# Per-token weights spread from three bfloat16 parts instead of two f32r parts, in an mLSTM and MLP kernel; three mask waits moved within VectorE's tiles

## The diff under test

The spreading matrix and the weights by token are bfloat16 now, and the weights are three parts in rows 0 to 7, 32 to 39 and 64 to 71 of one tile of 72 rows. VectorE makes them with five operations on 8 rows (cast, subtract, two casts, subtract) where there were two (cast, subtract). The split stands behind "stack3" in tile 3, where it stood ahead of it. On VectorE alone, the steps "es0", "es1" and "es2" stand behind other steps of their tiles; TensorE's order within its tiles is as before.

```diff
--- before.py
+++ after.py
@@ -36,6 +36,7 @@
 HG = NH // NG
 assert HG == KC
 VW = DV + 2
+WE_ROWS = 72
 GW = HG * VW
 HID = 2048
 NJ = HID // P
@@ -81,7 +82,7 @@
 AFTER[0] = ["stack0"]
 AFTER[1] = ["stack1"]
 AFTER[2] = ["stack2", "stats"]
-AFTER[3] = ["wT", "stack3", "mean_var"]
+AFTER[3] = ["stack3", "wT", "mean_var"]
 AFTER[4] = ["wbc", "es0", "kturn0", "kturn1", "xn0"]
 AFTER[5] = ["o0", "kturn2", "kturn3", "kT", "turn00"]
 AFTER[6] = ["es1", "pv0", "turn01", "xn1"]
@@ -98,6 +99,9 @@
 
 
 DVE_AFTER = {j: list(steps) for j, steps in AFTER.items()}
+DVE_AFTER[4] = ["wbc", "kturn0", "kturn1", "es0"]
+DVE_AFTER[6] = ["pv0", "turn01", "es1"]
+DVE_AFTER[8] = ["pv1", "es2", "center0"]
 DVE_AFTER[10] = ["heads0", "pv2", "es3"]
 
 
@@ -143,7 +147,7 @@
 
 
 START = 1
-DVE_OWN = 74
+DVE_OWN = 77
 
 
 class Count:
@@ -193,7 +197,7 @@
 
         ident = sb("ident", [P, P], F32)
 
-        spread = sb("spread", [P, NG, P], F32R)
+        spread = sb("spread", [P, NG, P], BF16)
         diag = sb("diag", [P, NH], F32)
         own_head = sb("own_head", [P, GW], F32)
         restart = sb("restart", [NH, BLOCK], F32)
@@ -222,7 +226,7 @@
 
 
         xt = sb("xt", [P, KC, 2, BLOCK], F16)
-        we_r = sb("we_r", [GR, BLOCK], F32R)
+        we_parts = sb("we_parts", [WE_ROWS, BLOCK], BF16)
 
         pair_r = sb("pair_r", [P, NH, P], F16)
         pair_l = sb("pair_l", [P, BLOCK], F16)
@@ -279,6 +283,7 @@
         tg, lf, ip, bc, mm, wr = (at[n] for n in ("tg", "lf", "ip", "bc", "mm", "wr"))
         uu, aa = bc, ip
         we = at["tg"]
+        rest, middle = at["mm"], at["bc"].bitcast(BF16)[:, 0:BLOCK]
         uhl = at["uhl"].bitcast(F16)[:, 0:BLOCK]
         a_hi = at["lf"].bitcast(F16)[:, 0:BLOCK]
         state = at["state"].rearrange("p (g n) -> p g n", g=NG)
@@ -486,12 +491,12 @@
 
             link(g.memset(w_gates[:, :, GR:G_LOW], 0.0))
             link(g.memset(w_gates[:, :, G_LOW + GR:P], 0.0))
-            link(g.memset(spread[:, :, :].bitcast(F32), 0.0))
+            link(g.memset(spread[:, :, :], 0.0))
             spread4 = spread[:, :, :].rearrange("p g (h d) -> p g h d", h=HG)
-            for f in (0, 32):
-                link(g.affine_select(out=spread4, in_=spread4.bitcast(F32), compare_op=ALU.not_equal, fill=1.0,
+            for f in (0, 32, 64):
+                link(g.affine_select(out=spread4, in_=spread4, compare_op=ALU.not_equal, fill=1.0,
                                      base=-f, pattern=[[-HG, NG], [-1, HG], [0, DQ]], channel_multiplier=1))
-            link(g.memset(we_r[:, :].bitcast(F32), 0.0))
+            link(g.memset(we_parts[:, :], 0.0))
             link(g.memset(diag[:, :], 0.0))
             for f in (0, 32):
                 link(g.affine_select(out=diag[:, :], in_=diag[:, :], compare_op=ALU.not_equal, fill=1.0, base=-f,
@@ -994,9 +999,14 @@
                         elif step == "wT":
 
                             dve.wait_ge(we_ready, i + 1)
-                            own.step(d.tensor_copy(we_r[0:NH, :], we[0:NH, :]))
+                            own.step(d.tensor_copy(we_parts[0:NH, :], we[0:NH, :]))
                             own.settle(dve, i)
-                            d.tensor_tensor(we_r[32:32 + NH, :], we[0:NH, :], we_r[0:NH, :].bitcast(F32),
+                            own.step(d.tensor_tensor(rest[0:NH, :], we[0:NH, :], we_parts[0:NH, :], ALU.subtract))
+                            own.settle(dve, i)
+                            own.step(d.tensor_copy(middle[0:NH, :], rest[0:NH, :]))
+                            own.step(d.tensor_copy(we_parts[32:32 + NH, :], rest[0:NH, :]))
+                            own.settle(dve, i)
+                            d.tensor_tensor(we_parts[64:64 + NH, :], rest[0:NH, :], middle[0:NH, :],
                                             ALU.subtract).then_inc(we_split, 1)
                         elif step == "mean_var":
 
@@ -1250,8 +1260,8 @@
 
                             pe.wait_ge(we_split, i + 1)
                             for g in range(NG):
-                                mm_ = t.matmul(bank(step)[:, g * BLOCK:(g + 1) * BLOCK], spread[0:GR, g, :],
-                                               we_r[:, :], start=True, stop=True)
+                                mm_ = t.matmul(bank(step)[:, g * BLOCK:(g + 1) * BLOCK], spread[0:WE_ROWS, g, :],
+                                               we_parts[:, :], start=True, stop=True)
                             mm_.then_inc(work_full, 1)
                         elif step.startswith("es"):
                             c, g = k // 2, k % 2
```

## What the kernel has to compute

```python
xn = _layernorm(x, axis=-1)
x = x + _L0_attn_ref(xn, Wq, Wk, Wv, Wog, Wig, big, Wfg, bfg, gamma, Wout) + _L0_ffn_ref(xn, w_gate, w_up, w_down)

# _mlstm_scan, one token (8 heads, DQ = 32, DV = 64)
f_log = jax.nn.log_sigmoid(f_t)
m_new = jnp.maximum(f_log + m, i_t)
F = jnp.exp(f_log + m - m_new)
I = jnp.exp(i_t - m_new)
C_new = F[..., None, None] * C + (I[..., None] * k_t)[..., :, None] * v_t[..., None, :]
n_new = F[..., None] * n + I[..., None] * k_t
h_num = jnp.einsum('bhd,bhdv->bhv', qs, C_new)
...
# _L0_ffn_ref
return jnp.einsum('bsh,dh->bsd', silu(gate) * up, w_down)
```

## Where the time went without the edit

| What | Value |
|---|---|
| median of 3 runs (lowest, highest) | 3109.54 us (3109.21, 3110.54) |
| profiled execution, its time | 3110.59 us |
| its span | 3108.9 us |
| busy share: PE, PE weight load, DVE, ACT, POOL | 98%, 71%, 75%, 36%, 25% |
| granted TensorE clock, mean | 0.998 |
| first and last start of "wbc" (L1253) | 106.6 and 3037.8 us, so 94.55 us a block |
| start to start, f16 matmuls of 256 and of 512 columns | 0.11 and 0.215 us |

### Profiler output for the unedited kernel

One profiled execution on the slowest core, in us unless ns is written; L12 is line 12 of the kernel. 1 busy time (PEld: TensorE's weight loads), 2 busy tenths in 40 slices (PEclk: granted clock), 3 DMA queues, 4 the chain that ended last, 5 costly groups with the idle time before them and its releaser, 6 DMA issues.

```text
span 3108.9 us, 62468 instructions
## 1 busy us (share of the span) xinstructions
PE 3047.3 (98%) x22090; PEld 2194.9 (71%) x22090; DVE 2347.1 (75%) x5913; ACT 1113.4 (36%) x2160; POOL 781.7 (25%) x1121
## 2 busy tenths in 40 slices
PE   4999999999999999999999999999999999999999
PEld 2677777777777777777777777777777777777776
DVE  7877777777777777777777777777777777777777
ACT  6333333333323333333333333333233333333332
POOL 4222222222222222222222222222222222222222
PEclk9999999999999999999999999999999999999999
DMA  5000000000000000000000000000000000000000
GB/s 224 8 14 13 13 7 7 13 13 13 13 0 13 13 13 13 7 7 13 13 13 13 7 7 13 13 13 13 0 13 13 13 13 7 7 13 13 13 13 7
DMA packets 20334, 51.09 MB, mean 16 GB/s; under 512 B 1506, under 2 KB 1634, under 8 KB 18274
## 3 DMA queue, kind: packets, MB, share of 16 engines
q1 hardware_dynamic: 20322, 50.95, 4.4%
HBM read 34.16 MB, written 16.78 MB: 16 GB/s over the span
## 4 chain that ended last, share of the span: by engine, by line
issue 73%; POOL 22%; PE 2%; DVE 1%; POOLq 1%; ACT 1%; DMA 0%; SPq 0%; DVEq 0%; ACTq 0%
POOL arena L555 9%; POOL pair_r L545 4%; POOL small L574 3%; POOL arena L565 2%; POOL begun L562 1%; POOL small L462 1%; DVE amax L757 1%; PE work L1154 0%; POOLq L554 0%; DMA arena<-w_v_dram 0%; POOL small L464 0%; POOL small L467 0%; POOL small L460 0%; PE work L1119 0%; ACT weights L611 0%
## 5 line engine op out<-in xcount | busy, mean ns | idle before, releaser
L1117 PE MATMUL work<-xt,weights 128*128 128x256 f16 x4608 | 1256.0, 273 | 0.0
L1119 PE MATMUL work<-xt,weights 128*128 128x256 f16 x4608 | 1256.0, 273 | 0.0
L1118 PE MATMUL work<-xt,weights 128*128 128x256 f16 x4608 | 1255.9, 273 | 0.0
L555 POOL TENSOR_TENSOR arena<-arena 128x256 f16<-128x256 f32 x512 | 359.5, 702 | 1628.2 <-ACT arena L689 1628.2
L689 ACT ACTIVATE arena<-arena 128x256 f16<-128x256 f32 x512 | 213.3, 417 | 1057.8 <-DVE arena L983 1057.8
L1117 PEld LDWEIGHTS work<-xt,weights 128*128 128x128 f16 x4608 | 478.5, 104 | 69.2
L1118 PEld LDWEIGHTS work<-xt,weights 128*128 128x128 f16 x4608 | 450.9, 98 | 69.7
L1119 PEld LDWEIGHTS work<-xt,weights 128*128 128x128 f16 x4608 | 450.8, 98 | 52.3
L1117 PE MATMUL acc<-weights,arena 128*128 128x512 f16 x1024 | 388.1, 379 | 0.5 <-POOL arena L555 0.5
L1118 PE MATMUL acc<-weights,arena 128*128 128x512 f16 x1024 | 388.1, 379 | 0.0
L1119 PE MATMUL acc<-weights,arena 128*128 128x512 f16 x1024 | 388.1, 379 | 0.0
(11 more groups left out here) (212 smaller groups left out, 4150.7 us busy)
## 6 DMA issues: line engine op xcount, KB each, us to landing
arena<-x_dram SPq DMA_DIRECT2D x33, 512.0 KB, 3.4
out_dram<-arena SPq DMA_DIRECT2D x32, 512.0 KB, 2.8
weights<-w_g_dram SPq DMA_DIRECT2D x4, 1024.0 KB, 13.2
weights<-w_u_dram SPq DMA_DIRECT2D x4, 1024.0 KB, 20.4
arena<-w_d_dram SPq DMA_DIRECT2D x4, 1024.0 KB, 27.2
arena<-w_qk_dram SPq DMA_DIRECT2D x1, 1024.0 KB, 6.3
arena<-w_v_dram SPq DMA_DIRECT2D x1, 1024.0 KB, 8.3
weights<-w_o_dram SPq DMA_DIRECT2D x1, 1024.0 KB, 25.4
```

The costliest lines, as they stand in the source:

```text
L555: g.tensor_tensor(hh[:, j % HB, 1, :], tt[:, j % 2, :], hh[:, j % HB, 0, :], ALU.subtract).then_inc(h_ready, 1)
L1117: t.matmul(dst, w[0], a[0], start=first, stop=False, skip_group_check=True)
L1118: t.matmul(dst, w[0], a[1], start=False, stop=False, skip_group_check=True)
L1119: return t.matmul(dst, w[1], a[0], start=False, stop=last, skip_group_check=True)
```

## Expected

TensorE, busy 98% of the span, was taken to bound the kernel: 27 us lost to the late split, net of the cheaper spread, less 2 us for the moved masks, gave 3134 us, range 3116 to 3143 us.

## On the chip

Run time went up by 0.83%.

The changed kernel took 3135.44 us (median; 3134.45 to 3136.40), the kernel before 3109.38 us on the same runs: a ratio of 1.0083, with a 95% interval of 1.0067 to 1.0099. It is 26 us slower. The profiled execution's span went from 3108.9 to 3134.7 us, at a granted TensorE clock of 0.997 where it was 0.998.

The account below looks back on a forecast made before the run.

Parts of the forecast that it names:

- TensorE bounds the kernel, so only its own sequence counts: In the loop TensorE is busy 98% of the span, so time changes only by its own sequence, 32 times.
- The spread itself gets 0.31 us cheaper a block: From last down matmul to exponent matmul, bfloat16 takes about 0.43 us instead of 0.74, 10 us in all.
- The late split costs 0.85 us a block net of that, 27 us: Behind the last stack, VectorE's parts come late; the exponent matmul starts at about 1054.6 instead of 1053.74, in 32 blocks.
- Moved mask waits take away at most part of an 8.7 us wait; 2 us: Moved mask products fill VectorE's idle time off the path, shortening at best TensorE's wait for head scaling; 2 us off.
- VectorE doesn't reach the split earlier because of anything moved later: VectorE starts each block behind the same ScalarE chain, so later moves don't bring it earlier to the split; no gain.
- The way to the other side, 3091 us if the split ran in time: VectorE reaches tile 3 earlier or stack copies avoid GpSimd: 10 us and up to 8.7 us gained; chance of faster 0.10.

## Looking back

### Why the prediction was right, and which of its terms were off

The change makes the kernel slower, 3135.4 us against 3109.4, because in each of the 32 blocks TensorE stands still for 1.34 us (3.1 us in the first) before it can spread the weights by token: VectorE makes the three bfloat16 parts behind the last stack of the tile, and the parts are ready 1.8 us after the stack. That this is the cause was shown by putting the split back ahead of the stack, with all else as changed: 3110.5 us, 25 us less. The forecast was 3134 us, with 3116 to 3143 as range.

- **TensorE bounds the kernel, so only its own sequence counts.** Right. Matched matmul by matmul, the two traces differ at two places of a block only: +1.19 us around the spread and -0.46 us around the transposes of the heads. With 1.7 us more in the first block these give 25.4 of the 25.8 us between the spans.
- **The spread itself gets 0.31 us cheaper a block.** Right: with the split in time, 0.44 us from the last down matmul to the exponent matmul, where the f32r spread has 0.74 us. In the changed kernel 0.21 us of it still show behind the wait: from the first spread matmul to the exponent matmul are 0.22 us (1064.22 to 1064.44) instead of 0.43 us.
- **The late split costs 0.85 us a block net of that, 27 us.** The mechanism is right, the term too small: it is 1.19 us (1.93 instead of 0.74), 38 us, and 1.7 us more in the first block. The stack took 2.07 us instead of 1.96 and started 0.11 us later behind the operation before it, and the five operations took 1.81 us instead of 1.70. The order of the two pieces of work and the length of the split both count: the old two-operation split put behind the stack, alone, made the kernel 7.6 us slower (3117.9 us), 0.30 us a block at the spread.
- **Moved mask waits take away at most part of an 8.7 us wait; 2 us.** Undersized: this was the step that missed. Moved alone in the kernel before, they gave 3096.4 us, 13.9 us less. That TensorE doesn't wait for the mask products themselves was right; but VectorE's head scaling stands behind them on the same engine. VectorE's idle time before the mask products fell from 187.2 to 23.7 us, and though other waits of VectorE grew (one from 31.9 to 90.3 us), the head scaling ends 2.3 us before TensorE asks for it, where it was 0.26 us late. And that wait was worth more than the profile's 8.7 us: 0.46 us a block, from 1.10 to 0.65 us between the matmuls around it, 15 us in all. With the mask waits put back into the changed kernel it took 3153.5 us.
- **VectorE doesn't reach the split earlier because of anything moved later.** Right: TensorE's wait for the split is 44.5 us with the masks moved and 44.6 us without.
- **The way to the other side, 3091 us if the split ran in time.** No run made VectorE reach the split earlier or took the stack copies away from GpSimd. With the split put ahead of the stack it did run in time, but the kernel took 3110.5 us, as the score matmuls, which need the stack, then started 0.44 us a block later than in the kernel before.

So the total was near by luck, because two misses cancel: about 40 instead of 27 us of loss, and 14 to 18 instead of 2 us of gain.

Why the head wait costs more than its entry: the profile counts the entry from the recorded end of the down matmul ahead (1090.18 + 0.38 = 1090.56) to the start of the transposes (1090.81), 0.25 us. Where nothing is waited for, the transposes start 0.21 us behind the start of that matmul (1100.87 to 1101.08), 0.17 us before its recorded end. These 0.17 us are lost too and stand in no entry; another 0.03 us lie between the transposes and the next tile (0.47 instead of 0.44 us). Two other waits behind a 512-column matmul show the same: the 1.34 us before the bfloat16 spread go with 1.49 us of lost time (1.93 instead of 0.44 us from down to exponent matmul), and the 0.58 us before the scores with 0.74 us (0.96 instead of 0.22 us from exponent matmul to scores). The f32r spread is different: without a wait it starts 0.31 us behind the down matmul, and with 0.27 us of wait only 0.30 us were lost. What happened in the 0.46 us: the scaling ended at 1090.66, 0.26 us after the transposes could have started, and they started 0.15 us after its end, of which 0.03 us lie between the start of their weight load (1090.78) and their own; how much of the 0.15 us the late weight load is to blame for was not tested. The Trainium skill, TensorE: Matmul & The Clock Gate, section "Step-by-step: what each phase is for", says that TensorE pulls weight loads ahead of matmuls in flight. The rows without a wait agree: the weight load starts at 1100.87 together with the down matmul, 0.21 us before its own.

### What to carry to other kernels

Put the end of a producer's new work on the consumer's timeline before choosing its place: here an operation chain of 1.8 us behind a stack of 2.1 us ended 1.3 us after TensorE wanted it, ahead of the stack it ended in time. When a change bundles several moves, run the one that is off the path in your own reading alone: here it gained 13.9 us where 2 were forecast, while the rest of the change lost 43 (3153.5 us with the mask waits put back). And measure what a wait of TensorE costs as the distance between the starts of the matmuls around it, with and without the wait: in three of the four waits compared here, the entry in the list of waits was 0.15 to 0.2 us too small.

### What the runs showed of the hardware

- A wait of 0.25 us before four f32 transposes cost 0.46 us, of 1.34 us before the bfloat16 spread 1.49 us, and of 0.58 us before the scores 0.74 us: a 512-column matmul is recorded with 0.38 us, but the next one can start 0.21 us behind its start, and the entries count from the recorded end.
- The f32r spread of 40 rows took TensorE 0.30 us more a block than the bfloat16 spread of 72 rows, for the same 2 x 256 columns (0.74 and 0.44 us from down matmul to exponent matmul).
- A copy or cast of VectorE that starts beside GpSimd's 0.67 us tensor product takes longer: the stack copy 0.78 us instead of 0.29, or, with the split first, the cast of 8 rows 0.67 us instead of 0.28. The copy, started 0.04 us behind GpSimd's operation at 1060.69, ended at 1061.51, 0.15 us behind its end. The Trainium skill, SBUF — State Buffer, section "Who interferes with whom", tells of a pair of ports that VectorE's copies and casts share with GpSimd, held by one operation to its end; this trace agrees. In the orders that were run, reordering VectorE's work only chose which operation paid the 0.4 to 0.5 us.
